# Attention heads of a two-layer model: the probability split in strict turns of two engines, and one maximum over 1024 columns

### What is the reference?

```python
helical = jnp.einsum('bhpsc,bhptc->bhst', qn, kn) / p
dot = jnp.einsum('bshd,bthd->bhst', qh, kh) / math.sqrt(hd)
attn = jax.nn.softmax(0.5 * dot + 0.5 * helical, axis=-1)
vh = v.reshape(b, s, h, hd)                 # hd = 16
out = jnp.einsum('bhst,bthd->bshd', attn, vh).reshape(b, s, e)
```

### What was edited?

GpSimd waits, before its part of a step's split, until VectorE has done its part of the step before, and the columns are parted 352 to 672. The two peek banks become one buffer of 1024 columns: TensorE fills both, and one instruction of VectorE takes the maximum (`K_CREDIT` 1). In a step TensorE multiplies scores, then peeks, then weighs. The first head's peeks go through three such pairs of banks, the first loads wait for one fill each, and ScalarE's copy of the result out comes three steps later (`BEFORE_COPY` 5).

```diff
--- before.py
+++ after.py
@@ -910,7 +910,7 @@
         high = s.sb("high", [P, 4, T // 2], F16)
         rest = s.sb("rest", [P, 4, T // 2], F16)
         v_head = s.sb("v_head", [P, SLOTS, QT, WIDE], F16)
-        maxima = s.sb("maxima", [P, QT * 4])
+        maxima = s.sb("maxima", [P, QT * 2])
         tile_max = s.sb("tile_max", [P, QT])
         shift_row = s.sb("shift_row", [QT, P], F16)
         out_copy = s.sb("out_copy", [P, 2, BLK])
@@ -929,22 +929,25 @@
         STEPS = 2 * QT
         QUADS = BH // SLOTS
         AHEAD = 3
-        BEFORE_COPY = 2
-        PEEKS = QT * 4
-        LAST_PEEKS = 23
-        EARLY = PEEKS - 2 * (LAST_PEEKS + 1)
-        TURN_AT = LAST_PEEKS + 1
-        ROWS_AT = TURN_AT + 1
+        BEFORE_COPY = 5
+        PEEKS = QT * 2
+        LAST_PEEKS = 22
+        EARLY = PEEKS - (LAST_PEEKS + 1)
+        TURN_AT = LAST_PEEKS + 2
         LOADS = 18 * 16
-        SPLIT = 448
-
-        W_CREDIT, H_CREDIT, R_CREDIT, K_CREDIT, O_CREDIT = 2 * STEPS, 4, 4, 2, 2
+        SPLIT = 672
+
+        W_CREDIT, H_CREDIT, R_CREDIT, K_CREDIT, O_CREDIT = 2 * STEPS, 4, 4, 1, 2
 
         def peeks_at(step):
 
             if step <= LAST_PEEKS:
-                return 1, range(EARLY + 2 * step, EARLY + 2 * step + 2)
-            return 2, range(2 * (step - TURN_AT), 2 * (step - TURN_AT) + 2)
+                return 1, range(EARLY + step, EARLY + step + 1)
+            return 2, range(step - LAST_PEEKS - 1, step - LAST_PEEKS)
+
+        def first_bank(m):
+
+            return (peek[:].rearrange("p j n -> p (j n)"), scores[:, 0], scores[:, 1])[m % 3]
 
         def later(quad, slot, by):
 
@@ -1000,9 +1003,10 @@
                         store_shift(*later(quad, slot, 1))
                     store_out(quad, slot, 1)
 
+                for slot in range(3):
+                    sp.wait_ge(ones_ready, slot + 1)
+                    load(0, slot)
                 sp.wait_ge(ones_ready, SLOTS)
-                for slot in range(3):
-                    load(0, slot)
                 store_shift(0, 0)
                 with sp.Fori(0, QUADS - 1) as quad:
                     for slot in range(SLOTS):
@@ -1024,21 +1028,37 @@
                         nc.gpsimd.tensor_copy(v_head[:, slot, :, 0:V_COLS], v[:, bass.ds(head, 1)].squeeze(1)).then_inc(v_ready, 1)
                         for step in range(STEPS):
                             pool.wait_ge(high_ready, head * STEPS + step + 1 + H_CREDIT)
+                            pool.wait_ge(rest_a_ready, head * STEPS + step + R_CREDIT)
                             nc.gpsimd.tensor_tensor(rest[:, step % 4, SPLIT:], probs[:, step % 4, SPLIT:], high[:, step % 4, SPLIT:],
                                                     ALU.subtract).then_inc(rest_b_ready, 1)
 
             @block.tensor
             def _(pe):
+                def first_peeks():
+
+                    pe.wait_ge(loaded[0], LOADS)
+                    for m in range(PEEKS):
+                        tile, part = divmod(m, 2)
+                        bank = first_bank(m)
+                        if m >= 3:
+                            pe.wait_ge(peek_read, m - 2 + K_CREDIT)
+                        for j in range(2):
+                            mm = nc.tensor.matmul(bank[:, tokens(j)], q[0:MAX_ROW, 0, 0, tile * P:(tile + 1) * P], k[0:MAX_ROW, 0, 0, tokens(part * 2 + j)],
+                                                  start=True, stop=True)
+                        mm.then_inc(peek_ready, 1)
+
                 def peek_scores(quad, slot, numbers):
 
                     head = quad * SLOTS + slot
                     for m in numbers:
-                        tile, blk = divmod(m, 4)
+                        tile, part = divmod(m, 2)
                         if m == 0:
                             pe.wait_ge(loaded[slot], (quad + 1) * LOADS)
                         pe.wait_ge(peek_read, head * PEEKS + m + 1)
-                        nc.tensor.matmul(peek[:, m % 2], q[0:MAX_ROW, slot, 0, tile * P:(tile + 1) * P], k[0:MAX_ROW, slot, 0, tokens(blk)],
-                                         start=True, stop=True).then_inc(peek_ready, 1)
+                        for j in range(2):
+                            mm = nc.tensor.matmul(peek[:, j], q[0:MAX_ROW, slot, 0, tile * P:(tile + 1) * P], k[0:MAX_ROW, slot, 0, tokens(part * 2 + j)],
+                                                  start=True, stop=True)
+                        mm.then_inc(peek_ready, 1)
 
                 def turn_shifts(quad, slot):
 
@@ -1085,11 +1105,11 @@
                             score(*later(quad, slot, 1), step + AHEAD - STEPS)
                         if step == TURN_AT and exists(last, slot, 1):
                             turn_shifts(*later(quad, slot, 1))
+                        peek_scores(*later(quad, slot, by), peeks)
                         weigh(quad, slot, step)
-                        peek_scores(*later(quad, slot, by), peeks)
 
                 pe.sem_inc(weighed, W_CREDIT)
-                peek_scores(0, 0, range(PEEKS))
+                first_peeks()
                 turn_shifts(0, 0)
                 for step in range(AHEAD):
                     score(0, 0, step)
@@ -1141,12 +1161,12 @@
                         dve.wait_ge(peek_ready, head * PEEKS + m + 1)
                         if m == 0:
                             dve.wait_ge(max_step, head + 1)
-                        nc.vector.tensor_reduce(maxima[:, m:m + 1], peek[:, m % 2], AX.X, ALU.max).then_inc(peek_read, 1)
+                        nc.vector.tensor_reduce(maxima[:, m:m + 1], peek[:].rearrange("p j n -> p (j n)"), AX.X, ALU.max).then_inc(peek_read, 1)
 
                 def shifts(quad, slot):
                     head = quad * SLOTS + slot
                     dve.wait_ge(peek_read, (head + 1) * PEEKS + K_CREDIT)
-                    nc.vector.tensor_reduce(tile_max[:], maxima[:].rearrange("p (t b) -> p t b", b=4), AX.X, ALU.max).then_inc(max_step, 1)
+                    nc.vector.tensor_reduce(tile_max[:], maxima[:].rearrange("p (t b) -> p t b", b=2), AX.X, ALU.max).then_inc(max_step, 1)
 
                 def shift_rows(quad, slot, first=False):
                     head = quad * SLOTS + slot
@@ -1170,10 +1190,10 @@
                         if exists(last, slot, 1) or step + 1 < STEPS:
                             split(head, step + 1)
                         by, numbers = peeks_at(step)
-                        if step == ROWS_AT and exists(last, slot, 1):
-                            shift_rows(*later(quad, slot, 1))
                         if exists(last, slot, by):
                             read_peeks(*later(quad, slot, by), numbers)
+                        if step == TURN_AT and exists(last, slot, 1):
+                            shift_rows(*later(quad, slot, 1))
                         if step == LAST_PEEKS and exists(last, slot, 1):
                             shifts(*later(quad, slot, 1))
 
@@ -1184,7 +1204,11 @@
                 dve.sem_inc(rest_a_ready, R_CREDIT)
                 for half in range(2):
                     dve.sem_inc(out_stored[half], 1)
-                read_peeks(0, 0, range(PEEKS))
+                for m in range(PEEKS):
+                    dve.wait_ge(peek_ready, m + 1)
+                    if m == 0:
+                        dve.wait_ge(max_step, 1)
+                    nc.vector.tensor_reduce(maxima[:, m:m + 1], first_bank(m), AX.X, ALU.max).then_inc(peek_read, 1)
                 shifts(0, 0)
                 shift_rows(0, 0, True)
                 read_peeks(0, 1, range(EARLY))
```

### Where does the old version spend its time?

The page is one execution under the profiler, slowest core; times in us unless marked ns, Lnnn a source line. Parts: engine busy times, 40 slices in busy tenths (PEclk is TensorE's granted clock), DMA queues, the critical chain, the costliest instruction groups (busy, mean ns, idle before and its releaser), DMA issues. The chain is left out here.

```text
span 5182.4 us, 68093 instructions
## 1 busy us (share of the span) xinstructions
PE 3695.5 (71%) x15374; PEld 1420.1 (27%) x15374; DVE 4091.0 (79%) x7784; ACT 3058.9 (59%) x4256; POOL 2570.1 (50%) x2075
## 2 busy tenths in 40 slices
PE   7984002222322697897679999999999999999568
PEld 3431001211212242343223333333333333333123
DVE  5535969999998455358789999999999999998352
ACT  5566212222221454245649898989989898999342
POOL 1000757777777101204626666666666666666312
PEclk9997556666666898999979999999999999999779
DMA  1015653333432200012431111111111111100300
GB/s 45 6 45 118 114 117 75 86 79 75 91 75 56 72 13 10 0 72 102 163 62 36 36 35 36 36 29 27 36 36 36 36 35 36 36 21 5 106 10 33
DMA packets 126542, 276.41 MB, mean 53 GB/s; under 512 B 41296, under 2 KB 70864, under 8 KB 117904
## 3 DMA queue, kind: packets, MB, share of 16 engines
q1 hardware_dynamic: 124208, 263.05, 21.4%
q10 hardware_dynamic: 1952, 9.18, 0.6%
HBM read 178.65 MB, written 93.36 MB: 52 GB/s over the span
## 5 line engine op out<-in xcount | busy, mean ns | idle before, releaser
L1027 POOL TENSOR_TENSOR att_heads_rest<-att_heads_probs,att_heads_high 128x576 f16<-128x576 f32 x1024 | 1393.1, 1361 | 830.9 <-ACT att_heads_high L1114 824.3
L1144 DVE TENSOR_REDUCE att_heads_maxima<-att_heads_peek 128x1 f32<-128x512 f32 x2048 | 1311.2, 680 | 94.2 <-PE att_heads_peek L1040 66.6
L1112 ACT ACTIVATE att_heads_probs<-att_heads_scores 128x1024 f32<-128x1024 f32 x1024 | 1073.4, 1048 | 242.3 <-PE att_heads_scores L1058 233.9
L1058 PE MATMUL att_heads_scores<-att_heads_q,att_heads_k 128*128 128x512 f16 (+1 forms) x4096 | 1065.4, 382 | 32.4 <-issue 20.6
L1114 ACT ACTIVATE att_heads_high<-att_heads_scores 128x1024 f16<-128x1024 f32 x1024 | 1074.5, 1049 | 0.0
L1164 DVE TENSOR_TENSOR att_heads_rest<-att_heads_probs,att_heads_high 128x448 f16<-128x448 f32 x1024 | 897.2, 877 | 58.2 <-POOL att_heads_rest L1027 43.8
L1843 PE MATMUL delta_scan_sums<-delta_scan_o_halves,main_identity 128*128 128x256 f32 x768 | 243.8, 491 | 956.1 <-POOL delta_scan_o_halves L1918 956.1
L1040 PE MATMUL att_heads_peek<-att_heads_k,att_heads_q 112*128 112x512 f16 x2048 | 684.2, 395 | 90.1 <-DVE att_heads_maxima L1144 48.3
L1058 PEld LDWEIGHTS att_heads_scores<-att_heads_q,att_heads_k 128*128 128x128 f16 (+1 forms) x4096 | 394.4, 98 | 455.7 <-ACT att_heads_high L1114 38.4
L1843 PEld LDWEIGHTS delta_scan_sums<-delta_scan_o_halves,main_identity 128*128 128x128 f32 x768 | 193.3, 257 | 1007.2 <-POOL delta_scan_o_halves L1918 969.4
L1074 PE MATMUL att_heads_out<-att_heads_high,att_heads_v_head 128*64 128x512 f16 x2048 | 418.2, 405 | 5.2 <-DVE att_heads_rest L1164 4.3
(11 more groups left out here) (245 smaller groups left out, 5043.1 us busy)
## 6 DMA issues: line engine op xcount, KB each, us to landing
delta_scan_record<-delta_record SPq DMA_DIRECT2D x64, 1026.0 KB, 10.9
att_heads_q<-att_hel SPq DMA_DIRECT2D x192, 128.0 KB, 3.1
att_heads_k<-att_hel SPq DMA_DIRECT2D x192, 128.0 KB, 3.3
delta_record<-delta_chunks_record SPq DMA_DIRECT2D x64, 256.5 KB, 4.8
att_hel<-att_hel_high SPq DMA_DIRECT2D x32, 512.0 KB, 4.4
att_hel<-att_hel_rest SPq DMA_DIRECT2D x32, 512.0 KB, 5.0
att_o<-att_heads_out_copy SPq DMA_DIRECT2D x256, 32.0 KB
att_out_parts<-att_o ACTq DMA_DIRECT2D x8, 1024.0 KB, 13.4
```

The lines of the kernel that those rows point to most:

```text
L1027: nc.gpsimd.tensor_tensor(rest[:, step % 4, SPLIT:], probs[:, step % 4, SPLIT:], high[:, step % 4, SPLIT:], ALU.subtract).then_inc(rest_b_ ...
L1058: mm = nc.tensor.matmul(scores[:, step % 2, tokens(j)], k[0:rows, slot, number, tile * P:(tile + 1) * P], q[0:rows, slot, number, tokens(h ...
L1112: nc.scalar.activation(probs[:, step % 4], scores[:, step % 2], ACT.Exp, scale=LOGIT_SCALE).then_inc(probs_ready, 1)
L1144: nc.vector.tensor_reduce(maxima[:, m:m + 1], peek[:, m % 2], AX.X, ALU.max).then_inc(peek_read, 1)
```

### What were the times without the change?

| what | value |
|---|---|
| median of 3 runs | 5188.1 us (5178.03 to 5193.08) |
| the profiled execution | 5184.21 us, span 5182.4 us |
| granted TensorE clock from 3500 to 4100 us | 0.99 |
| busy from 3500 to 4100 us (600 us) | TensorE 570.30, VectorE 575.26, ScalarE 538.92, GpSimd 385.98 us |
| GpSimd, its part of the split, all 1024 | 1393.1 us busy, 1361 ns each |
| VectorE, its part of the split, all 1024 | 897.2 us busy, 877 ns each |
| VectorE, maxima over 512 columns, all 2048 | 1311.2 us busy, 680 ns each |
| ScalarE, exponentials, 2 x 1024 | 1073.4 and 1074.5 us busy, 1048 and 1049 ns each |

### Faster or slower?

Run time went down by 2.6%.

| what | before | after |
|---|---|---|
| median | 5190.59 us (4 runs, 5178.03 to 5195.21) | 5051.07 us (4 runs, 5049.4 to 5052.12) |
| ratio | 1 | 0.9735, 95% interval 0.9717 to 0.9752 |
| the profiled execution's span | 5182.4 us | 5048.8 us |
| VectorE's split, mean of 1024 | 877 ns (448 columns) | 865 ns (672 columns) |
| GpSimd's split, mean of 1024 | 1361 ns (576 columns) | 852 ns (352 columns) |

A forecast was written before the change was run, and what follows sets the result against it. VectorE, stretched by GpSimd's split, was taken as the bound, with TensorE's 1.96 us a step as floor. Saving 133 us in the steps and some 8 at the start gave 5188 - 141 = 5047, predicted 5050 us, range 4990 to 5135.

The forecast's parts named there:

- the bound: Attention heads' stage: VectorE, stretched by GpSimd's overlapping split, sets the mean of 2.143 us a step; TensorE's 1.96 us is floor.
- the maximum over 1024 columns: VectorE's one maximum in a step: about 1.2 us where the pair took 1.29.
- VectorE's 672 columns: VectorE's part of a step's split, run alone: 0.85 to 0.92 us.
- the credit for the gain: GpSimd's wait for VectorE's split before it removes the overlap, saving 133 us over 1,024 steps; TensorE's work is the same.
- The two slow each other: GpSimd's 1.28 us split of the next step runs over VectorE's, whose median is 0.83 us against a least of 0.61.
- The single maximum: In VectorE's step: 0.88 for the split plus 1.2 for the maximum, less about 0.1 of overlap, near 1.98 us.
- GpSimd's 352 columns: GpSimd's part of a step's split: 0.78 us, scaled from 1.28 us for 576 columns.
- The step after: Attention heads' stage: 2.01 us a step, from VectorE's 1.98 and TensorE's 1.96, coupled by one peek pair in flight.
- the stage's start: Start of the attention heads' stage: some 8 us gained from earlier loads and three banks for the first head's peeks.
- The way it could have been slower: Single pair of peek banks leaves reduce, peek and split in series: about 2.3 us a step, about 5350 us; slower 0.09.

### Why was the prediction right, and which step of it was not?

**The main cause.** A step is one tile of 128 keys; in it VectorE and GpSimd each subtract their columns (the split) and VectorE takes its maxima. The kernel gained because VectorE's split of the probabilities no longer has to stand behind GpSimd's. Before, the mean of VectorE's split was 877 ns against a least of 607 ns, although it is 448 columns; now it is 865 ns for 672 columns, 31 ns above its least. The mean step fell from 2.140 to 2.024 us, against an undisturbed pace of 1.96 us that stayed. That is 118.4 of the 133.6 us between the two spans. What shows it: the changed kernel with both GpSimd's wait and TensorE's new order taken out, and all else kept, needed 5174.71 us in place of 5051.07, and the mean of VectorE's split rose to 1031 ns.

**What held.** The prediction named the bound: VectorE, stretched by GpSimd in some steps, sets the mean, and TensorE's 1.96 us is the floor. It counted 1.2 us for the maximum over 1024 columns, measured 1.22; 0.85 to 0.92 us for VectorE's 672 columns, measured 0.858 at the median. The predicted time was 5050 us, the measured one 5051.07.

**The step that failed: the credit for the gain.** The prediction gave it to GpSimd's new wait alone and said of TensorE only that its work is the same. Without the wait the changed kernel took 5040.05 us, not slower. The new order (score, peeks, weigh) brings VectorE's split ahead of GpSimd's in each step, so that GpSimd is held and not VectorE; that is as good, because GpSimd has room. With the old order but the wait kept, the time was 5056.15 us. Each of the two suffices at one maximum and 672 columns; without both the gain is gone. In the kernel before, with 672 columns, the wait was needed: 5092.88 us with it, 5164.85 without, and 5138.03 with the new order in its place. So the mechanism, splits that no longer hold VectorE, was right, and what brings it about was only half seen.

**"The two slow each other".** This was loose. The one that starts first keeps its length, the other is held: in the kernel before, with VectorE 0.10 us ahead, 0.62 us and 1.65 us for GpSimd; with GpSimd 0.02 us ahead, 1.28 us and 1.74 us for VectorE. Had the prediction read this, it would have asked who comes first in the new order.

**The single maximum.** The prediction's sum counted on one maximum of 1024 columns, 1.2 us in place of 1.29 us for two, to bring VectorE to 1.98 us a step. It carries little of the gain by itself: with it and 672 columns but splits that collide, the kernel took 5174.71 us, and its steps 2.146 us ((4833.8 - 2638.3) / 1023), no better than the 2.140 before. Where the splits are clean, the kernel without it, without the new order and without the other parts at the head's boundary and start took 5092.88 us, 42 us more than the whole change; 14.3 us of these lie ahead of the first exponential (2653.8 against 2639.5 us). TensorE's order is little of it, as the changed kernel with the old order and the wait took 5056.15 us; the remainder was not taken apart.

**Terms that were off.** GpSimd's 352 columns take 0.852 us, not 0.78 as scaled from 576: the time did not shrink in proportion to the columns. It cost nothing, as GpSimd has room. The step after was counted as 2.01 us, from 1.98 us for VectorE and a loss by coupling to TensorE. In the changed kernel VectorE goes at 1.96 us in most steps (from 3604.87 to 3606.83 us, for one), with one peek pair in flight, and the mean of 2.024 us comes from some longer steps that the sum does not have; that the two lie so close is luck. The steps saved 118.4 us where 133 were counted, and the stage's start 13.2 us where 8 were; about 5 us of it lie before the first maximum (2603.5 to 2598.4 us), the rest in the first head's peeks. The misses offset each other in part: 141 us were counted, and 133.6 us measured between the spans. Between the medians it is 139.5 us, as the profiled execution before (5184.21 us) lies under its median. The mechanism carried the forecast; that it is within 2 us of the measured time is luck.

**The way it could have been slower.** The prediction feared that the single pair of peek banks would put the maximum, the peeks and the split in series, with a step of about 2.3 us. VectorE idled 26.4 us in all before its maxima for want of peeks, out of more than 2000. What can make the change slower is the share of columns: with 448 for VectorE and all else of the change, the turns of the two splits took 2.15 us and the kernel 5234.57 us.

### What carries over to other kernels?

When two engines get in each other's way, find out which of them is held and which has room, and arrange the order so that the one without room starts first; it can be done with a wait or by where a third engine puts its work. Taking away one part of a change at a time can show every part as idle when two do the same job, so take away both before judging. Strict turns add their hand-overs to the cycle: check that both parts and both hand-overs fit into the pace of the slowest other engine, and move the shares until they do.

### What was not expected of the hardware?

VectorE's subtraction of two SBUF operands took 0.626 us at the median for 448 columns and 0.858 us for 672, in kernels where it is undisturbed. The Trainium skill, page "VectorE: DVE Perf Modes", section "The TRN2 errata — SBUF-src ops pay a fixed extra latency per instruction", gives (N+151)/0.96 ns for a float32 addition of two tensors, an estimate of 0.624 and 0.857 us; this case's trace agrees for a float32 subtraction with float16 output.

GpSimd took 1.276 us for 576 columns and 0.852 us for 352, medians without a collision: 1.89 ns for each added column, (1276 - 852) / 224, and by a straight line through these two, an estimate, about 0.19 us that do not depend on the columns (852 - 352 x 1.89 = 187 ns).

The held instruction does not wait for the whole of the first and then run its whole length. In six collisions looked at, in four kernels, it ended 0.13 to 0.15 us sooner than that. For example, with 672 columns and GpSimd 0.30 us ahead, GpSimd ended at 3642.35 us and VectorE's split at 3643.06, 0.71 us later, where its own length is 0.84.

Two kernels whose code differs by one wait took 5164.85 and 5092.88 us. Without the wait the engines drift against each other: GpSimd, released by ScalarE, started 1.84 us apart (3658.48 to 3660.32 us) against VectorE's 1.96 us (3658.47 to 3660.43), until it was the one in front and VectorE's split took 1.46 us.
